# Self-attention: the product of negated maximum and score scale made on GpSimd in place of ScalarE

**Trace summary.** The page is one execution under the profiler, slowest core; times in us unless marked ns, Lnnn a source line. Parts: engine busy times, 40 slices in busy tenths (PEclk is TensorE's granted clock), DMA queues, the critical chain, the costliest instruction groups (busy, mean ns, idle before and its releaser), DMA issues.

```text
span 1495.3 us, 28665 instructions
## 1 busy us (share of the span) xinstructions
PE 1238.7 (83%) x10071; PEld 828.5 (55%) x10071; DVE 1030.1 (69%) x1766; ACT 822.3 (55%) x1576; POOL 609.8 (41%) x772
## 2 busy tenths in 40 slices
PE   5999999999999998776767777777775676599998
PEld 3566676667766675444545545555453454446665
DVE  2465687777761225699999999999995999922211
ACT  2355566665652214687788887888882545421111
POOL 2122233333320000488888888888872333400000
PEclk7699999999999999899899999999995667779999
DMA  8200000110000001000000000000000000000000
GB/s 216 92 2 1 0 2 16 42 58 2 0 1 0 0 1 56 1 2 0 0 0 0 0 1 1 0 0 0 0 0 1 0 1 0 1 0 14 14 14 15
DMA packets 17940, 20.75 MB, mean 14 GB/s; under 512 B 2067, under 2 KB 16341, under 8 KB 17621
## 3 DMA queue, kind: packets, MB, share of 16 engines
q1 hardware_dynamic: 17877, 19.88, 4.4%
HBM read 15.68 MB, written 4.19 MB: 13 GB/s over the span
## 4 chain that ended last, share of the span: by engine, by line
PE 56%; DVE 18%; issue 13%; ACT 5%; POOL 3%; POOLq 3%; DVEq 1%; DMA 0%; ACTq 0%
PE SP L542 8%; DVE nmx L1389 8%; PE MP L656 8%; PE SP L807 8%; PE TP L561 7%; PE MP L572 4%; PE SP L677 4%; PE SP L726 4%; PE SP L525 4%; POOLq L409 2%; PE MP L587 2%; DVE ET L1401 2%; POOL E L410 2%; PE SP L705 2%; DVE mx L1143 1%
## 5 line engine op out<-in xcount | busy, mean ns | idle before, releaser
L1389 DVE TENSOR_REDUCE nmx<-SP 128x1 f32<-128x1024 f32 x256 | 311.5, 1217 | 15.1 <-PE SP L726 14.4
L1009 ACT ACTIVATE hT<-SP,nms,sim_scale 128x1024 f32<-128x1024 f32 x256 | 308.4, 1205 | 12.1
L410 POOL TENSOR_SCALAR E<-hT,rfac 128x1024 f16<-128x1024 f32 x256 | 287.3, 1122 | 43.5 <-issue 43.5
L726 PE MATMUL SP<-kq,ET 128*128 128x512 bf16 x512 | 168.1, 413 | 98.8 <-ACT hT L1009 94.8
L736 PEld LDWEIGHTS TP<-ident,E 128*128 128x128 f16 x2048 | 140.5, 104 | 97.7 <-POOL E L410 59.3
L736 PE MATMUL TP<-ident,E 128*128 128x128 f16 x2048 | 169.4, 230 | 16.1 <-POOL E L410 15.1
L1401 DVE TENSOR_SCALAR ET<-TP 128x1024 bf16<-128x1024 f16 x256 | 173.7, 679 | 2.0 <-PE TP L736 1.7
L955 ACT ACTIVATE ET<-TP 77x512 f32<-77x512 f32 x192 | 108.8, 591 | 115.3 <-PE TP L561 115.3
L369 POOL TENSOR_TENSOR E<-E,rec 128x1232 f32<-128x1232 f32 x32 | 72.0, 2252 | 189.6 <-DVE rec L1176 129.4
L369 POOL TENSOR_TENSOR hT<-hT,rec 128x1232 f32<-128x1232 f32 x32 | 72.3, 2259 | 175.9 <-DVE rec L1176 128.9
L542 PE MATMUL SP<-kq,QTr 128*128 128x308 f32 (+3 forms) x384 | 135.1, 462 | 3.3 <-DVE V L1086 2.5
(11 more groups left out here) (198 smaller groups left out, 2110.9 us busy)
## 6 DMA issues: line engine op xcount, KB each, us to landing
X<-in_x SPq DMA_DIRECT2D x4, 512.0 KB, 7.5
big<-in_L_xattn_W SPq DMA_DIRECT2D x2, 1024.0 KB, 11.8
scratch<-AT SPq DMA_DIRECT2D x4, 512.0 KB, 2.7
A<-scratch SPq DMA_DIRECT2D x2, 1024.0 KB, 5.3
big<-in_L_xattn_ff_w SPq DMA_DIRECT2D x1, 2048.0 KB, 7.4
out<-X SPq DMA_DIRECT2D x4, 512.0 KB, 2.9
w_L_xattn_ff_w<-in_L_xattn_ff_w SPq DMA_DIRECT2D x1, 1024.0 KB, 10.5
hT<-in_L_xattn_Wk SPq DMA_DIRECT2D x3, 256.0 KB, 6.9
```

The lines of the kernel that those rows point to most:

```text
L410: g.tensor_scalar(RN[:, i, :], EX[:, i, :], rfac[:, i:i + 1], HROUND, ALU.mult, ALU.add).then_inc(signal("sa_rn"), 1)
L726: mm = pe.matmul(SP[:, 2 * (h % 2) + c, :], QM[:, h, :], KT1[:, h // HH, b * S + c * 512:b * S + (c + 1) * 512], start=True, stop=True)
L1009: s.activation(EX[:, h % SAB, :], SP[:, 2 * (h % 2):2 * (h % 2) + 2, :].rearrange("p a n -> p (a n)"), ACT.Exp, bias=nms[:, h % 2:h % 2 + ...
L1389: v.tensor_reduce(nmx[:, h % 2:h % 2 + 1], SP[:, 2 * (h % 2):2 * (h % 2) + 2, :].rearrange("p a n -> p (a n)"), AX, ALU.max, negate=True). ...
```

**Timings so far.**

- median of 3 runs: 1488.71 us (1485.51 to 1488.98)
- span of the profiled execution: 1495.3 us
- TensorE busy: 1238.7 us (83%)
- VectorE busy: 1030.1 us (69%)
- ScalarE busy: 822.3 us (55%)
- GpSimd busy: 609.8 us (41%)
- self-attention, first to last maximum: 614.8 to 1121.9 us
- 750 to 900 us: busy of 150 us: VectorE 145.06, GpSimd 125.16, ScalarE 122.54, TensorE 107.62
- one exponential (ScalarE), one accumulator read behind it: 1.205 us, 0.191 us
- one maximum, reciprocal, eviction (VectorE): 1.217, 0.152, 0.679 us
- one rounding, mask product (GpSimd): 1.122, 0.614 us

**Reference program.**

```python
def _fq(x, delta, zp, n_bits):
    xi = _round_ste(x / delta) + zp
    xq = jnp.clip(xi, 0.0, 2.0 ** n_bits - 1.0)
    return (xq - zp) * delta
...
    # q, k, v: projections of h1 = layernorm(x)
    sim = jnp.einsum('bhid,bhjd->bhij', _fq(q, dq, 128.0, 8), _fq(k, dk, 128.0, 8)) * SCALE
    attn = jax.nn.softmax(sim, axis=-1)
    out = jnp.einsum('bhij,bhjd->bhid', _fq(attn, dw, 0.0, 8), _fq(v, dv, 128.0, 8))
    return out @ wo + bo
```

**Modification.** ScalarE no longer makes nms; GpSimd does, with a tensor_tensor product of the same two columns. On GpSimd the product for head h+1 stands ahead of the rounding of head h, and the one for head 0 of the next tile ahead of the rounding of head 15. GpSimd waits for the maximum, and ScalarE for the product alone.

```diff
--- before.py
+++ after.py
@@ -409,8 +409,18 @@
                 g.drain()
                 g.tensor_scalar(RN[:, i, :], EX[:, i, :], rfac[:, i:i + 1], HROUND, ALU.mult, ALU.add).then_inc(signal("sa_rn"), 1)
 
+            def sa_bound(t, h):
+
+                i = h % 2
+                pool.wait_ge(signal("sa_max"), t * H + h + 1)
+                g.tensor_tensor(nms[:, i:i + 1], nmx[:, i:i + 1], sim_scale[:, 0:1], ALU.mult).then_inc(signal("sa_nms"), 1)
+
             def sa_tile(t, last):
                 for h in range(H):
+                    if h < H - 1:
+                        sa_bound(t, h + 1)
+                    elif not last:
+                        sa_bound(t + 1, 0)
                     sa_round(t, h)
 
                     if h % 2 and not last:
@@ -421,6 +431,7 @@
             pool.wait_ge(signal("a_q"), 6 * NCH)
             for pair in range(H // 2):
                 sa_mask(0, pair)
+            sa_bound(0, 0)
             sa_tile(0, False)
             with pool.Fori(1, T - 1) as t:
                 sa_tile(t, False)
@@ -1001,8 +1012,6 @@
             def sa_exponentials(t, h):
                 k = t * H + h
                 i = h % 2
-                act.wait_ge(signal("sa_max"), k + 1)
-                s.activation(nms[:, i:i + 1], nmx[:, i:i + 1], ACT.Copy, scale=sim_scale[:, 0:1]).then_inc(signal("sa_nms"), 1)
                 act.wait_ge(signal("sa_nms"), k + 1)
                 if not (isinstance(t, int) and k < SAB):
                     act.wait_ge(signal("sa_rn"), k - SAB + 1)
```

**Estimate beforehand.** VectorE looked like the limit before, GpSimd nearly as full; after the change GpSimd's load (2.12 us a head) and a loop (2.13) bound it. Taking 2.18 against 1.99, 0.19 x 256 = 49 us, gave 1538 us, 8 in 10 between 1512 and 1568.

**After the run.** Slower: a run takes 2.6% more time than it did.

The changed kernel takes 1530.7 us (median of 4, 1524.72 to 1532.67) against 1488.85 us of the kernel before (1485.51 to 1494.12) on the same chip: the medians lie 42 us apart. The ratio of the runs is 1.0255 (95% interval 1.0215 to 1.0294), so 2.5% slower, which is 38 us. The profiled execution of after spans 1522.7 us, the fastest of its four; that of before spans 1495.3 us, a little more than any of its four lasted. So the two traces lie 27 us apart, and differences between stages are safer read from them than the total.

The account below looks back on a forecast made before the run.

Parts of the forecast that it names:

- its place: The self-attention stage of 256 maxima, from 614.8 to 1121.9 us, 1.99 us a head, where the change acts.
- the loop that it named: On GpSimd's in-order queue: bound(k), exponential, reciprocal, rounding, mask product, bound(k+2); 4.27 us for two heads, 2.13 a head.
- relieving ScalarE of 0.294 us a head gives nothing: On ScalarE: it idles 69.3 us before the small product, so the 0.294 us per head relieved is not scarce.
- GpSimd's added product costs load: On GpSimd: 0.191 us, next operation 0.08 us later; a pair takes 4.24 us in place of 3.70, 2.12 a head.
- the hand-offs lengthen the path: From maximum to exponential: latency grows by a hand-off to GpSimd, 0.17 us, and a second to ScalarE, estimated 0.15.
- the first hand-off: From VectorE to GpSimd: 0.17 us, taken from GpSimd's start 0.32 us after a 0.15 us reciprocal starts.
- the last hand-off: From GpSimd's product to ScalarE's exponential: estimated at 0.15 us within the loop.
- a delay by VectorE's order: On VectorE: its order delays a reciprocal, beyond the loop's 2.13 us a head; 2.18 a head was taken.
- nothing outside the stage changes: Outside the stage of the self-attention's maxima: no change expected.
- The named way to a faster time: GpSimd absorbs the product in gaps, score banks free sooner, 0.03 us a head less: 1481 us; held unlikely, faster 0.06.

**Why the prediction was right.**

The forecast was 1538 us (1512 to 1568), slower with 0.88; measured were 1530.7 us. Its direction, its place and the loop that it named held. Its sizes did not: a load and a loop, each put about 0.3 us too long for a pair of heads, stood in for stalls that it hardly counted, and that the total fits so well is in part luck.

The main cause: after the change, ScalarE's exponential of a head waits for a small product in GpSimd's queue, behind the rounding two heads back and, every other head, a mask product. A kernel in which ScalarE still made its own product, and GpSimd an additional one that nobody read, took 1503.4 us, 0.8% more than the kernel before. With one wait added, of each exponential on that unread product, it took 1528.7 us, 2.3% more; the changed kernel takes 2.5% more. So of the 38 us that 2.5% are, some 12 are the time of the added instruction on a nearly full engine and some 22 (16 to 29 with the intervals of the two ratios) the dependency on GpSimd's queue; the remaining 3 are within the measurements' spread. The traces give the same split: the stage lasts 507.1 us before, 517.2 with the unread product and 541.4 changed. The last 24 us match the time that GpSimd's product waits for maxima: 2.7 us in the whole kernel with the unread product, 26.6 in the changed one.

- That relieving ScalarE of 0.294 us a head gives nothing: right. Its busy time fell from 822.3 to 747.5 us, and the stage grew from 507.1 to 541.4 us.
- That GpSimd's added product costs load: right, but the term was mis-sized. It was reckoned at 0.19 + 0.08 = 0.27 us a head. The trace of the changed kernel shows the rfac product starting 0.14 us after the product ahead of it (1003.78, 1003.92), though each is 0.19 us long: two small operations in a row overlap. The pair of heads takes 3.97 us on GpSimd and not 4.24; with one bias sum of 0.69 us a tile of 16 heads that is 2.03 us a head, what the kernel with the unread product ran at. The Trainium skill's "GPSIMD Engine Reference", section "Instruction dispatch", says that completion of an instruction holds back what waits on its semaphore and not the next GpSimd instruction; the 0.14 us spacing agrees.
- That the hand-offs lengthen the path: wrong. From maximum to exponential the way through an idle GpSimd takes 0.30 us (0.08 to the product, 0.19 for it, 0.03 to the exponential), where ScalarE's own took 0.35. The prediction had put the first hand-off at 0.17, as ahead of another product, and estimated 0.15 for the last.
- That the new order closes a loop (product, exponential, reciprocal, rounding, mask, product two heads on): right as a mechanism, by the kernel with the added wait. Its length was mis-sized: it was summed to 4.27 us for two heads, and in an undisturbed stretch of the changed kernel it is 3.97, from the exponential at 1004.00 to that at 1007.97. Of the 0.30 us, 0.12 lie in the last hand-off (0.03 us and not 0.15) and 0.14 between the exponential's start and the reciprocal's, which is 1.33 us and not 1.47. These 3.97 us are no more than GpSimd's own load, so that 2.13 us a head as summed comes close to the 2.123 measured is luck.
- What fills the gap from 2.03 to 2.12 us a head are stalls, as when VectorE's statistics delay a maximum and GpSimd idles 0.67 us. The prediction had named a delay by VectorE's order (of a reciprocal), put 0.05 us a head on top of the loop for it, and took 2.18: 0.06 x 256 = 15 us too much in the stage. Before, four exponential buffers stood between the exponentials and the rounding; now an exponential can be no more than two heads ahead of the rounding, so such a stall is kept.
- That nothing outside the stage changes: right, as far as the traces show; from the last maximum to the end it took 373.7 us after and 373.4 before. But the stage grew by 34 us and not by the 49 forecast, and the medians of the kernels lie 42 us apart: the few us between were not found in any stage, and they bring the total nearer to the forecast.
- The named way to a faster time, GpSimd taking the product in its gaps, did not come about. With the drain ahead of the rounding left out in both kernels, which takes 0.09 us a head off GpSimd, its bare load with the product is 1.94 us a head, a little less than the 1.97 at which that kernel runs without the product. Still the one with the product took 1513.6 us and the other 1488.4: the queue costs 25 us also where GpSimd's load alone would not set the pace.

The order behind this is also in the Trainium skill: "PSUM — Partial Sum Buffer", section "Engine vs sequencer instructions", calls the queues of ScalarE, VectorE and GpSimd strict first in, first out. The trace of the changed kernel agrees: a maximum ends at 1003.26, and its product starts at 1003.78, when the mask product ahead of it is through.

Left open: how much of the 22 us of the wait goes through TensorE's clock. From 700 to 1100 us the mean granted clock was 0.94 before, 1.00 with the unread product, 0.90 with the wait added and 0.91 in the changed kernel; where it is at the lower of its two levels (1.2 GHz against 2.4), a pair of score products takes 1.01 us in place of 0.60. VectorE's idle time for scores rose from 5.0 to 14.5 us of 400 with the wait, so part of the loss may come that way, as a consequence of the wait. The loss does not need it: in the two kernels without the drain the clock was 0.95 and 0.96, and the one with the product on GpSimd still took 25 us longer. No run held the clock fixed.

**What to carry to other kernels.**

Moving a small operation off an engine with slack bought nothing here, and its price wasn't its duration: ask behind what it will stand in the new engine's queue, and which engine will now wait for that queue. An operation between two stages that were decoupled by buffers, put onto the engine behind the buffers, takes their depth away, even if that engine's load alone would not set the pace. To tell load from dependency, add the instruction with nobody reading it, and then add only the wait.

**What the hardware showed that was not expected.**

- Two 128x1 products in a row on GpSimd start 0.14 us apart, though the profile gives each 0.19 us. With a drain between, the rounding starts 0.36 us after the product ahead of it (1003.92 to 1004.28). With the drain left out, and the rounding no longer reading that product's result, it is still 0.27 us and not 0.14 (1006.28 to 1006.55 in the changed kernel without the drain): the drain cost only 0.09 us.
- A small product costs less path on an idle GpSimd than on ScalarE: 0.30 us from the end of a maximum to the exponential against 0.35.
- TensorE's granted clock differed between kernels with the same matmuls per head, in these profiled executions: from 700 to 1100 us it was 1.00 with the unread product and 0.80 where each rounding came a head later.
